# Score passes of a graph-attention kernel: one maximum over four PSUM banks instead of two over two banks each

## The diff under test

The two reductions of a step, each over 1024 elements of two banks and placed before and after the split of the scores, become one reduction over 2048 elements of four banks, placed after the split. It waits for both signals of `spread`, and signals once; `spread` waits once for each group, before its first bank.

```diff
--- before.py
+++ after.py
@@ -1368,10 +1368,10 @@
             ve.tensor_scalar(EDGE, EDGE, -1.0e30, None, ALU.mult)
             ve.drain()
 
-            def maxima(g, half):
-                ve.wait_ge(sem("bm"), 2 * (o * NG + g) + half + 1)
-                ve.tensor_reduce(BMALL[o][:, g * U + 2 * half:g * U + 2 * half + 2, :].rearrange("p b h -> p (b h)"),
-                                 PSA[:, 2048 + 1024 * half:3072 + 1024 * half].rearrange("p (k e) -> p k e", e=P),
+            def maxima(g):
+                ve.wait_ge(sem("bm"), 2 * (o * NG + g) + 2)
+                ve.tensor_reduce(BMALL[o][:, g * U:(g + 1) * U, :].rearrange("p b h -> p (b h)"),
+                                 PSA[:, 2048:4096].rearrange("p (k e) -> p k e", e=P),
                                  AX.X, ALU.max).then_inc(sem("bmr"), 1)
 
             for step in range(-2, NG):
@@ -1392,15 +1392,13 @@
                         ve.wait_ge(sem("tb"), 2 * (G - 1))
                     ve.tensor_reduce(x, PRD.rearrange("p u (h d) -> p (u h) d", d=DK), AX.X, ALU.add)
                     ve.drain()
-                if g >= 0:
-                    maxima(g, 0)
                 if n < NG:
                     ve.tensor_tensor(halves(mid), x, halves(x), ALU.subtract)
                     ve.tensor_tensor(BT[:, 0:NW], x, halves(x), ALU.subtract)
                     ve.drain()
                     ve.tensor_tensor(halves(low), BT[:, 0:NW], halves(mid), ALU.subtract).then_inc(sem("att"), 1)
                 if g >= 0:
-                    maxima(g, 1)
+                    maxima(g)
             ve.drain()
 
             for s in range(SL):
@@ -1466,8 +1464,8 @@
                 G = o * NG + g
                 pe.wait_ge(sem("tb"), 2 * G + 1)
                 for u in range(U):
-                    if u % 2 == 0 and g:
-                        pe.wait_ge(sem("bmr"), 2 * (G - 1) + u // 2 + 1)
+                    if u == 0 and g:
+                        pe.wait_ge(sem("bmr"), G)
                     pe.matmul(PS[4 + u], identb[:, :], NEG[g % SL][:, u, :].unsqueeze(1).to_broadcast([P, H1, P]),
                               start=True, stop=False, skip_group_check=True)
                     ins = pe.matmul(PS[4 + u], SEL[:, u, :], ATB[g % 2], start=False, stop=True, skip_group_check=True)
```

## What the kernel has to compute

```python
def seg_softmax(att, idx, n):
    m = jax.ops.segment_max(att, idx, num_segments=n)
    e = jnp.exp(att - m[idx])
    s = jax.ops.segment_sum(e, idx, num_segments=n)
    return e / (s[idx] + 1e-16)
...
att, v = edge_msgs(K[row], Q[col], V[row], e1, e2)
att_i, v_i = edge_msgs(K[col], Q[row], V[col], e2, e1)
att = seg_softmax(att, col, n)
att_i = seg_softmax(att_i, row, n)
```

## Where the time went without the edit

| what | value |
|---|---|
| time, median of 3 runs | 3971.53 us (3970.58 to 3973.02) |
| time of the profiled execution | 3969.6 us |
| its span from first to last instruction | 3967.8 us |
| mean granted TensorE clock | 0.832 |
| first and second score pass, first to last maximum | 1828.1 to 2359.2 us, 2727.0 to 3251.7 us |
| maxima (L1373), both passes | 416, 507.9 us busy |
| chain that ended last, 2060 to 2090 us | L1373 48.3%, L1393 21.7%, wait of VectorE's drain at L1389 19.9% |
| chain that ended last, 1828 to 2400 us | L1373 22.9%, issue 16.4%, DMA into the gathered rows 12.2%, gathers (L1342) 12.1%, DMA out of them (v_dst) 10.2% |
| VectorE busy, 2800 to 2900 us | 93.91 us |
| TensorE matmul busy, 2800 to 2900 us; granted clock | 75.27 us; 1.00 |
| DMA share, 2800 to 2900 us | 1.01 |

### One profiled run, no edit

The page is one execution under the profiler, slowest core; times in us unless marked ns, Lnnn a source line. Parts: engine busy times, 40 slices in busy tenths (PEclk is TensorE's granted clock), DMA queues, the critical chain, the costliest instruction groups (busy, mean ns, idle before and its releaser), DMA issues.

```text
span 3967.8 us, 52094 instructions
## 1 busy us (share of the span) xinstructions
PE 2577.6 (65%) x13590; PEld 1796.4 (45%) x13692; DVE 2420.3 (61%) x4965; ACT 1719.2 (43%) x4345; POOL 2728.9 (69%) x2661
## 2 busy tenths in 40 slices
PE   4300004555564994387777869997777769996697
PEld 1100003333354563134444538885444448884356
DVE  7644454555553112536999976667999986665452
ACT  1333320000011121225666658885666658884550
POOL 4777777777767777577777748987777745555640
PEclk6555556877776997697999989998999989997798
DMA  4444448533344773588999977878998866664200
GB/s 140 154 152 153 156 156 174 197 105 105 105 99 147 235 235 117 170 266 253 274 275 276 275 175 201 221 193 230 273 278 272 268 181 171 174 172 121 75 1 33
DMA packets 767484, 720.00 MB, mean 181 GB/s; under 512 B 389089, under 2 KB 661163, under 8 KB 767068
## 3 DMA queue, kind: packets, MB, share of 16 engines
q1 hardware_dynamic: 645116, 399.08, 35.0%
q0 software_dynamic: 115136, 314.24, 26.7%
q10 hardware_dynamic: 6944, 3.34, 0.3%
HBM read 482.09 MB, written 243.22 MB: 183 GB/s over the span
## 4 chain that ended last, share of the span: by engine, by line
DVE 19%; issue 16%; PE 14%; POOL 13%; ACT 9%; DMA 6%; DVEq 6%; ACTq 2%; POOLq 1%; SPq 0%
DVE META L1373 9%; POOL rec_src L520 6%; PE ps L624 6%; ACT AR L1667 5%; DVE AR L1393 4%; DVEq L1389 4%; ACT AR L1669 3%; DMA AR<-kv_tab,META 2%; ACTq L1668 2%; POOL AR L1342 2%; PE ps L1421 2%; DMA v_dst<-AR 2%; DVE BIGR L604 1%; PE ps L1650 1%; PE ps L2383 1%
## 5 line engine op out<-in xcount | busy, mean ns | idle before, releaser
L1342 POOL DMA_INDIRECT AR<-kv_tab,META x832 | 791.5, 951 | 269.7 <-issue 246.7
L492 POOL DMA_INDIRECT rec_dst<-AR,slot_e x400 | 407.6, 1019 | 169.2 <-issue 169.2
L1611 POOL TENSOR_TENSOR AR<-AR 128x896 f32<-128x896 f32 x208 | 351.1, 1688 | 248.0 <-ACT AR L1676 247.3
L1373 DVE TENSOR_REDUCE META<-ps 128x8 f32<-128x1024 f32 x416 | 507.9, 1222 | 18.0 <-PE ps L1473 2.1
L624 PE MATMUL ps<-AR 128*128 128x256 f32 x832 | 300.5, 526 | 289.9 <-issue 215.2
L578 POOL DMA_INDIRECT AR<-xn_tab,META x416 | 397.0, 954 | 130.7 <-issue 116.1
L1576 DVE TENSOR_TENSOR BIGR<-BIGR,ps 128x260 f32 x832 | 354.2, 426 | 217.4 <-PE ps L1650 132.3
L1650 PE MATMUL ps<-AR 128*128 128x260 f32 x1664 | 413.9, 392 | 2.1 <-POOL AR L1611 2.0
L624 PEld LDWEIGHTS ps<-AR 128*128 128x128 f32 x832 | 208.3, 262 | 382.9 <-issue 339.5
L520 POOL DMA_INDIRECT rec_src<-AR,slot_e x290 | 291.1, 1004 | 91.7 <-issue 87.2
L1471 PE MATMUL ps<-AR,identb 128*128 128x512 bf16 x832 | 331.7, 399 | 7.2 <-issue 1.1
(11 more groups left out here) (430 smaller groups left out, 5753.4 us busy)
## 6 DMA issues: line engine op xcount, KB each, us to landing
v_dst<-AR SPq DMA_DIRECT2D x104, 384.0 KB, 3.9
AR<-v_dst SPq DMA_DIRECT2D x104, 384.0 KB
v_src<-AR SPq DMA_DIRECT2D x104, 384.0 KB, 5.0
AR<-v_src SPq DMA_DIRECT2D x104, 384.0 KB
AR<-in_W_qvk SPq DMA_DIRECT2D x44, 608.0 KB
rec_raw<-AR SPq DMA_DIRECT2D x40, 640.0 KB, 3.2
AR<-rec_dst SPq DMA_DIRECT2D x104, 192.0 KB
AR<-rec_src SPq DMA_DIRECT2D x104, 192.0 KB
```

What stands on the lines that cost most here:

```text
L492: pool.indirect_dma_start(rec_tab[0], bass.IndirectOffsetOnAxis(ap=slot_e[0][:, c * CC + k:c * CC + k + 1].bitcast(U32), axis=0), RD[s][0] ...
L1342: pool.indirect_dma_start(KVR[s][:, u, 0:KV], None, kv_tab, bass.IndirectOffsetOnAxis(ap=META[o][:, g * U + u, 0:1].bitcast(U32), axis=0)) ...
L1373: ve.tensor_reduce(BMALL[o][:, g * U + 2 * half:g * U + 2 * half + 2, :].rearrange("p b h -> p (b h)"), PSA[:, 2048 + 1024 * half:3072 + 1 ...
L1611: pool.tensor_tensor(v, v, VB[s][:, :, D:SROW].unsqueeze(3).to_broadcast([P, U, H1, DK]), ALU.mult).then_inc(sem("pv"), 1)
```

## Timing with the edit

The kernel needs nearly the same time, 0.29% more.

| what | before | after |
|---|---|---|
| time, median | 3971.53 us | 3982.71 us |
| ratio to before | 1 | 1.0029 (95% interval 1.0021 to 1.0037) |
| profiled execution: its time, its span | 3969.6, 3967.8 us | 3993.14, 3991.4 us |
| pass 1 and 2: first to last multiply (L1386) | 533.5, 525.4 us | 532.2, 527.5 us |
| pass 1 and 2: last multiply to first scan (L1410 before, L1408 after) | 10.8, 11.7 us | 16.1, 16.7 us |

The change makes the kernel 0.3% slower. The profiled execution after lies 10 us above the median of its kernel, so the whole spans are not to be compared; the two score passes inside them are compared instead, each from a single profile. Counted from the first multiply to the first scan, pass 1 went from 544.3 to 548.3 us and pass 2 from 537.1 to 544.3 us: 4.0 + 7.1 = 11.1 us, and the medians differ by 11.2 us.

The account below looks back on a forecast made before the run. VectorE was taken to bound both score passes, with GpSimd the next floor; about 175 of 208 steps times 0.06 us gave 10 us less, so 3961.5 us, between 3953 and 3971.

Parts of the forecast that it names:

- the spread stays hidden: In each step, TensorE's eight products after the single maximum take at most 2.2 us, within VectorE's 2.8 us of other work.
- The price of the merge: VectorE, per step: one instruction fewer saves 0.05 to 0.08 us of fixed time, 0.07 us taken; elements cost 1.06 ns each.
- The sum of 175 steps times 0.06 us: Over both score passes, about 175 of 208 steps each gain 0.06 us, 10 us in all.
- this floor: GpSimd's gathers with their issue take 5.02 us a group, capping the gain near 0.07 us a step.
- only 30 steps of that pass: First pass: in some 30 steps gathers and their transfers already lead, so nothing comes back there.
- The rival named with it: Lower TensorE clock: spread over 3.5 us, VectorE waits some 1 us in 20 steps, near 3982 us; chance of slower 0.10.

## Looking back

### Why the prediction was wrong

The forecast was 3961.5 us (3953 to 3971), faster; measured were 3982.71 us against 3971.53, ratio 1.0029 (1.0021 to 1.0037). In what follows, a pass is one of the two score passes of 104 groups, and a spread is the eight products by which TensorE fills the four banks that the maxima of a group read.

**The main cause is the end of each score pass.** There the last groups have no multiply and no sum of a further group between their maxima, so VectorE and TensorE only pass banks to and fro. With two half maxima and a signal each, one engine reads a pair of banks while the other writes the other pair; with one maximum over four banks they take turns. From the last multiply of a pass to the first scan behind its last maximum it took 10.8 and 11.7 us before and 16.1 and 16.7 us after: 10.3 us of the 11.1 us by which the passes grew (the medians: 11.2 us). With halves put back in the last three groups of each pass alone the kernel took 3972.81 us, level with the kernel before (0.9997, interval 0.9988 to 1.0006). With the merged maximum put into those groups alone, all others as before, it took 3988.01 us, the whole loss (1.0033, interval 1.0020 to 1.0045). Part of the longer end is TensorE's lower clock: in the second pass, with filler products that kept the clock up, it was 14.1 us in place of 16.7.

**The step that failed is "the spread stays hidden".** The forecast compared the spread, at most 2.2 us, with 2.8 us of VectorE's other work in a step. That was right where a step has such work and TensorE its full clock: the spread takes 1.9 us and VectorE does not wait. It was carried over to all 208 steps. For the last two groups of each pass there is no such work, the 2.8 us are zero, and VectorE waited 3.48 and 3.27 us for the spreads at the end of the second pass. Nothing was reckoned for it.

**The price of the merge was right.** The forecast set 0.07 us a step and used 0.06 in its sum; the median step went from 5.09 to 5.03 us. One maximum takes 2285 ns in place of twice 1222, and the start of an instruction overlaps the end of the last, so that less than the difference of 159 ns comes back. The slope it used, 1.06 ns an element, was a little high: from 1024 to 2048 elements it is (2285 - 1222) / 1024 = 1.04 ns. The Trainium skill, "VectorE: DVE Perf Modes", section on the perf-mode tier table, has tensor_reduce at one element per cycle from any source. At the clock of 0.96 GHz that the page gives, that is 1.04 ns by estimate, and the trace agrees.

**The sum of 175 steps times 0.06 us, 10 us, did not arrive in either pass.** In the first pass GpSimd's gathers take 525 to 528 us from first to last in each kernel measured, one every 1.26 us or a group every 5.03 us, the last multiply starts 16 to 18 us behind the last gather, and the multiplies took 532 to 535 us in all eight kernels, with steps of 5.09 us or of 5.03. Even in the kernel before, VectorE's 5.09 us a step did not lengthen the pass: it stood idle 1.82 and 3.94 us ahead of its last two multiplies. The forecast named this floor at 5.02 us a step, but took out only 30 steps of that pass; it should have taken out the pass. In the second pass the steps at TensorE's lower clock used up the gain: 86 steps in its middle took 439.7 us before, 440.1 after, and 434.4 with four more products a group in TensorE's wait, which keep the granted clock at 1.00. (All multiplies of that pass took 525.4, 527.5 and 521.5 us; kernels with steps of 5.09 us lie between 525.4 and 529.0.) With these filler products and the halves at the pass ends the kernel took 3968.50 us, 0.9985 times the kernel before (0.9976 to 0.9994), and its passes show the gain in the second alone (537.1 to 532.4 us).

**The rival named with it had the price right and the place wrong.** It said that VectorE waits some 1 us in steps at the lower clock, 20 of them, ending near 3982 us. Apart from the first and last groups there were 15 such steps, each longer by 0.9 to 1 us, but what they cost in the end is about 6 us, of the second pass; that its time matches the measured one is chance. In the first pass they delay nothing, as the gathers are no sooner there.

One point stays open. The kernel with the merged maximum in the last groups alone came out 14 us over the kernel before, where its profile shows 11.8 us (5.5 and 6.2 us) at the pass ends; the interval covers both.

### What to carry to other kernels

Before merging two operations that hand over a shared buffer in two halves, ask which engine filled one half while the other was read, and check the fill and the end of the loop apart from the steady step: there the work that hides the hand-over is missing. A saving on VectorE is worth nothing in a stretch where another engine (here GpSimd's gathers, 1.26 us each without a gap) sets the length, even if VectorE looks like the bound in the chain of waits. A TensorE that had slack at its full clock can be short of it at half; price the wait at both.

### What the hardware showed unexpectedly

TensorE's clock fell in the middle of the second pass after the change where it had not before. Before, that pass ran from 2727 to 3235 us with no product of the spreads at the lower clock; TensorE's idle time, about 1.3 us a step, came mostly as two waits (0.64 and 0.60 us, or 0.92 and 0.29). After, with as much idle time in one wait of 1.36 us ahead of each spread, the clock fell seven times from 2742 to 3235 us, each time for about 3.5 us. Four more products of 512 columns in that wait held it at 1.00. That the long wait is what brings the falls is not shown. In the first pass they came without it: eight times in the kernel before, with two waits a step. In the kernel that differs from it only in the last groups there were again eight there, between 1970 and 2113 us, and one in the second pass. The lower level is half of the full one: products of 512 columns start 0.42 us apart instead of 0.21, 1.2 and 2.4 GHz. The Trainium skill, "TensorE: Matmul & The Clock Gate", section "Wait — 56ns, not 53.3ns?", gives 426.7 and 215.7 ns for these, and the trace agrees.

The same falls of the clock were harmless before: in the first pass of the kernel before, eight of them between 2119 and 2262 us, each over all or the larger part of a spread, left every step at 5.08 to 5.16 us. A spread had more time there. The one that began at 2119.19 us had until 2123.71 us, 4.5 us later, when the second half maximum started; after the change the spread from 2826.92 us has until 2829.51 us, 2.6 us, and at the lower clock it takes 3.6 us.
